# Fourth projection block for set 1's pair swap, four key rows per unit on GpSimd's queue, and a rearranged start, in an attention and FFN layer on eight cores

**Profiler page.** One profiled execution on the slowest core, in us unless ns is written; L12 is line 12 of the kernel. 1 busy time (PEld: TensorE's weight loads), 2 busy tenths in 40 slices (PEclk: granted clock), 3 DMA queues, 4 the chain that ended last, 5 costly groups with the idle time before them and its releaser, 6 DMA issues.

```text
span 173.2 us, 2748 instructions; the slowest of 8 cores (169.9 to 173.2 us)
## 1 busy us (share of the span) xinstructions
PE 150.6 (87%) x853; PEld 101.0 (58%) x853; DVE 121.0 (70%) x447; ACT 108.5 (63%) x199; POOL 81.8 (47%) x122
## 2 busy tenths in 40 slices
PE   3975699978999999979999889799999998999910
PEld 3833487664573465546556446455488776787900
DVE  1458726979545979888886988549849639468880
ACT  2834627694564896976677666766555397874800
POOL 8883017749439772443609692526743380202020
PEclk9999858985557999999999999999999999999975
DMA  3799940335143432431302000000000000000102
GB/s 91 183 236 179 272 167 0 129 76 183 25 178 79 144 95 61 163 72 19 68 11 49 2 0 0 0 6 0 0 0 4 0 0 0 0 2 0 64 4 64
DMA packets 5971, 11.37 MB, mean 66 GB/s; under 512 B 1729, under 2 KB 3522, under 8 KB 5922
## 3 DMA queue, kind: packets, MB, share of 16 engines
q1 hardware_dynamic: 4576, 9.27, 19.2%
q0 software_dynamic: 800, 1.49, 4.0%
q10 hardware_dynamic: 578, 0.40, 0.9%
HBM read 4.60 MB, written 0.52 MB: 30 GB/s over the span
## 4 chain that ended last, share of the span: by engine, by line
PE 44%; DVE 12%; POOL 11%; ACT 11%; issue 10%; DMA 8%; SPq 1%; POOLq 1%; DVEq 0%; ACTq 0%
PE banks L696 8%; PE banks L782 7%; PE banks L742 6%; PE banks L783 6%; PE banks L721 6%; DMA ropes<-rope 4%; ACT probs L967 3%; POOL probs L524 3%; DMA qT_all<-lo_all 2%; DVE banks L1247 2%; POOL qT_all L465 2%; DMA x_sb<-x 2%; DVE work L1305 2%; PE banks L587 2%; ACT alone_all L1033 2%
## 5 line engine op out<-in xcount | busy, mean ns | idle before, releaser
L1247 DVE CUSTOM_DVE_ANT_0 banks<-banks,later 128x128 f32<-128x128 f32 (+3 forms) x128 | 59.6, 517 | 20.7 <-PE banks L696 20.5
L967 ACT ACTIVATE probs<-banks 128x512 f32<-128x512 f32 (+1 forms) x88 | 44.5, 558 | 11.5 <-PE banks L721 10.7
L696 PE MATMUL banks<-alone_all,qT_all 96*128 96x512 f32 (+1 forms) x88 | 40.5, 467 | 4.5 <-DMA qT_all<-lo_all 1.3
L721 PE MATMUL banks<-qT_all,alone_all 104*128 104x128 f32 (+3 forms) x128 | 37.4, 352 | 2.1 <-ACT probs L967 1.2
L524 POOL TENSOR_SCALAR_AFFINE_SELECT probs<-probs 128x512 f32<-128x512 f32 x32 | 20.3, 638 | 34.3 <-ACT probs L967 34.2
L696 PEld LDWEIGHTS banks<-alone_all,qT_all 96*128 96x128 f32 x88 | 18.4, 210 | 23.1 <-DVE rowmax L1247 9.9
L721 PEld LDWEIGHTS banks<-qT_all,alone_all 104*128 104x128 f32 x128 | 24.6, 209 | 6.7 <-ACT probs L967 4.2
L742 PE MATMUL banks<-probs,v_sb 128*32 128x128 f32 (+3 forms) x256 | 24.4, 479 | 0.8 <-POOL probs L524 0.5
L439 POOL TENSOR_TENSOR rstd<-veps,neg_half 128x4 f32<-128x4 f32 x8 | 8.5, 1066 | 25.6 <-DVE veps L1199 25.6
L1247 DVE DVE_READ_ACCUMULATOR2_ANT rowmax<- 128x1 f32 x128 | 17.8, 139 | 0.0
L1033 ACT ACTIVATE alone_all<-banks,scales 128x512 fp32r<-128x512 f32 x15 | 10.4, 690 | 11.1 <-PE banks L783 11.0
(11 more groups left out here) (141 smaller groups left out, 247.7 us busy)
## 6 DMA issues: line engine op xcount, KB each, us to landing
ffn_f<-ffn_w SPq DMA_DIRECT2D x4, 704.0 KB, 14.6
w_hi<-ffn_f SPq DMA_DIRECT2D x4, 704.0 KB, 3.5
work<-work SPq DMA_DIRECT2D x6, 128.0 KB, 2.2
qT_all<-hi_all POOLq DMA_DIRECT2D x12, 64.0 KB, 1.9
alone_all<-hi_all SPq DMA_DIRECT2D x45, 16.0 KB
ropes<-rope SPq DMA_DIRECT2D x2, 256.0 KB, 6.2
out<-x_sb SPq DMA_DIRECT2D x4, 128.0 KB, 2.1
alone_all<-lo_all SPq DMA_DIRECT2D x24, 16.0 KB
```

Source lines behind the costliest of these rows:

```text
L696: nc.tensor.matmul(banks[:, BANK_S + n % SRING, 0:len(heads) * nk], qT[0:QK_ROWS, u % QRING, qt * P:nk], kT[0:QK_ROWS, u % KRING, heads[0] ...
L721: last = nc.tensor.matmul(banks[:, BANK_E + n % ERING, i * nq:(i + 1) * nq], kT[0:SCORE_ROWS, u % KRING, head, kt * P:(kt + 1) * P], qT[0: ...
L967: nc.scalar.activation(probs[:, kt, heads[0]:heads[-1] + 1, 0:nq], banks[:, BANK_E + n % ERING, 0:len(heads) * nq].rearrange("p (h n) -> p ...
L1247: last = nc.vector.tensor_tensor_reduce(score, score, later[:, (TILES - 1 - qt) * P:], 1.0, MASKED, ALU.add, ALU.max, rowmax[:, b, qt, hea ...
```

**Timings so far.**

- time, median of 3 runs: 174.77 us
- profiled execution: 174.96 us
- its span (slowest core, core 2): 173.2 us
- spans of the eight cores: 169.9 to 173.2 us
- busy: PE, PEld, DVE, ACT, POOL: 87%, 58%, 70%, 63%, 47%
- PE idle before the scores of L696 for query rows: 1.3 us
- chain that ended last: PE, DVE, POOL, ACT, issue, DMA: 44%, 12%, 11%, 11%, 10%, 8%

**Task.**

```python
x = L0_attn_x                                   # (16, 512, 128) float32, 16 heads of 8
h = layernorm(x)
qkv = h @ qkv_w.T + qkv_b                       # q, k, v: (b, heads, n, 8)
q, k = apply_rope(q, cos, sin), apply_rope(k, cos, sin)
# apply_rope(t) = t * cos + rotate_half(t) * sin; rotate_half swaps the members of each pair
scores = einsum('bhid,bhjd->bhij', q, k) * 8 ** -0.5      # causal mask
attn = softmax(scores)
y = (attn @ v) @ proj_w.T + proj_b
x = x + layernorm(y)
f = layernorm(x)
f = silu((f @ w1.T) * s1) * ((f @ w2.T) * s2)
f = gelu((f @ h1.T) * t1)
f = gelu((f @ h2.T) * t2)
x = x + layernorm((f @ w3.T) * s3)
```

**Change tried.**

- The weights have a fifth block of columns: set 1's swapped columns. TensorE projects it behind the picking of set 0's first half, in place of four extra matmuls, and ScalarE leaves it with its bias; the two swap DMAs of set 1 go. The swaps of sets 2 and 3 are issued by SyncE behind unit 2's key rows.
- For each of the units 2 to 7, GpSimd issues 4 of the 12 key row DMAs, in front of its 3 query row DMAs; SyncE issues the other 8.
- ScalarE clears all of the values' tiles; GpSimd cleared half of them. The selection matrices are made by four copies for each half of a pair of units, with broadcast reads. The DMAs of the constant rows of the keys move from the start to behind unit 2's rows. Set 0's second low part is taken ahead of the first maxima.
- Extra matmuls in the steps 4 to 14 go from nine to four, and the side work of the first 12 steps is moved by a step or two.

```diff
-EARLY = 12
+EARLY = 13
-POOL_KEY_ROWS = 3
-PROJECTED = 4
+POOL_KEY_ROWS = 4
+PROJECTED = 5
...
-    for step, name in ((6, "xn1"), (8, "set2"), (10, "set3"), (11, "v1")):
+    for step, name in ((7, "xn1"), (8, "set2"), (10, "set3"), (12, "v1")):
...
-WARM_PICKED = 4
-
-WARM_STEPS = {4: 1, 6: 1, 7: 2, 9: 1, 10: 1, 12: 1, 14: 2}
-PICK1_STEP, VALUES0_STEP, UNIT1_STEP = 2, 3, 5
+
+WARM_STEPS = {6: 1, 9: 1, 11: 1, 14: 1}
+PICK1_STEP, VALUES0_STEP, UNIT1_STEP = 2, 4, 3
...
-            sp.wait_ge(set_left, 1)
-            swap_pairs(1)
-            for n in (2, 3):
-                sp.wait_ge(f_empty[f_bank(f"set{n}")], f_uses(f"set{n}"))
-                swap_pairs(n)
             for u in range(2, UNITS):
                 wait_for_set(sp, u // PAIR)
                 wait_for_slot(sp, u)
-                key_rows(sp, u, range(POOL_KEY_ROWS if u == 2 else 0, KEY_ROWS), k_in[u % KRING])
+                key_rows(sp, u, range(POOL_KEY_ROWS, KEY_ROWS), k_in[u % KRING])
+                if u == 2:
+                    for n in (2, 3):
+                        sp.wait_ge(f_empty[f_bank(f"set{n}")], f_uses(f"set{n}"))
+                        swap_pairs(n)
...
                 if part == 0:
-                    pool.wait_ge(swapped_in[n - 1], 16 * 2)
+                    if n == 1:
+                        pool.wait_ge(set_left, 2)
+                    else:
+                        pool.wait_ge(swapped_in[n - 2], 16 * 2)
                     nc.gpsimd.tensor_tensor(main, main, ropes[:, 0, :], ALU.mult).then_inc(rope_pool, 1)
...
-            def query_rows(u):
+            def unit_rows_in(u):
 
                 n, at, _ = unit_rows(u)
                 wait_for_set(pool, n)
-                if u >= QRING:
-
-                    pool.wait_ge(e_full, STEPS * (u - QRING + 1))
+                wait_for_slot(pool, u)
+                key_rows(nc.gpsimd, u, range(POOL_KEY_ROWS), k_in_pool[u % KRING])
                 for part, source in enumerate((hi, hi, lo)):
                     nc.gpsimd.dma_start(qT[ROWS * part:ROWS * (part + 1), u % QRING, :].bitcast(F32),
                                         source[at:at + ROWS, n, :].bitcast(F32)).then_inc(q_in[u % QRING], 16)
...
-            for part in range(4):
+            for part in range(3):
                 rotate(1, part)
-            wait_for_slot(pool, 2)
-            key_rows(nc.gpsimd, 2, range(POOL_KEY_ROWS), k_in_pool)
-            query_rows(2)
+            pool.wait_ge(v_cleared, 3)
+            nc.gpsimd.memset(ones_col[:, 1], 1.0).then_inc(consts_made, 1)
+            rotate(1, 3)
+            unit_rows_in(2)
+            for r in range(KRING):
+                nc.gpsimd.dma_start(kT[QK_ROWS:SCORE_ROWS, r], max_ones).then_inc(max_ones_in, 16)
...
                     if s == STEPS * (u - 1) + QUERY_STEP:
-                        query_rows(u)
+                        unit_rows_in(u)
...
             pick_rows(0)
-            keep_warm(WARM_PICKED)
+
+            pe.wait_ge(rope_dve, 4)
+            nc.tensor.matmul(banks[:, BANK_E + 2], wqkv[:, 4 * P:5 * P], xnT[:], start=True, stop=True).then_inc(set1_full, 1)
...
+            act.wait_ge(set1_full, 2)
+            nc.scalar.activation(raw[:, 0, 1, :], banks[:, BANK_E + 2], ACT.Identity, bias=qkb[:, 3:4]).then_inc(set_left, 1)
```

More of the change, by code:

```diff
@@ L134 @@
 WARM_FIRST = 28
-WARM_PICKED = 4
-WARM_STEPS = {4: 1, 6: 1, 7: 2, 9: 1, 10: 1, 12: 1, 14: 2}
-PICK1_STEP, VALUES0_STEP, UNIT1_STEP = 2, 3, 5
+WARM_STEPS = {6: 1, 9: 1, 11: 1, 14: 1}
+PICK1_STEP, VALUES0_STEP, UNIT1_STEP = 2, 4, 3
 XN0_BANKS = BANK_F, BANK_O
 FIRST_BANKS = (BANK_E, BANK_E + 1), (BANK_E + 2, BANK_S + 2)
-PICK_BANKS = (BANK_F, BANK_E, BANK_O), (BANK_E + 2, BANK_E, BANK_O)
+PICK_BANKS = (BANK_F, BANK_E, BANK_O), (BANK_F, BANK_E, BANK_O)
 UNIT1_BANKS = BANK_E + 1, BANK_O
@@ L176, in build @@
         wproj = sb("wproj", [P, D])
-        qkb = sb("qkb", [P, 3])
+        qkb = sb("qkb", [P, 4])
         vb = sb("vb", [1, D])
@@ L253, in build @@
         ffn_in = sem("ffn_in")
-        swapped_in = [sem(f"swapped_in{n}") for n in range(1, SETS)]
+        swapped_in = [sem(f"swapped_in{n}") for n in range(2, SETS)]
         k_in = [sem(f"k_in{r}") for r in range(KRING)]
         q_in = [sem(f"q_in{r}") for r in range(QRING)]
-        k_in_pool = sem("k_in_pool")
+        k_in_pool = [sem(f"k_in_pool{r}") for r in range(KRING)]
         minus_made = sem("minus_made")
@@ L396, in swap_pairs @@
                 for odd in range(2):
-                    sp.dma_start(swapped[odd::2], main[1 - odd::2]).then_inc(swapped_in[n - 1], 16)
-            sp.wait_ge(set_left, 1)
-            swap_pairs(1)
-            for n in (2, 3):
-                sp.wait_ge(f_empty[f_bank(f"set{n}")], f_uses(f"set{n}"))
-                swap_pairs(n)
+                    sp.dma_start(swapped[odd::2], main[1 - odd::2]).then_inc(swapped_in[n - 2], 16)
             for u in range(2, UNITS):
@@ L479, in gelu_low @@
                                         ALU.subtract).then_inc(gelu_lo, 1)
[L482 to L487, removed]
             nc.gpsimd.memset(all_ones[:], 1.0)
@@ L491, in _, with make_pick @@
             pool.wait_ge(pick_made, 1)
[L492 to L498, removed]
+            def make_pick(g):
+                q_rows, k_rows = (ident_r[:, at + ROWS * g:at + ROWS * (g + 1)].bitcast(F32) for at in (0, P // 2))
+                parts = [pick[:, g, n].rearrange("p (c r) -> p c r", r=ROWS) for n in range(4)]
+                nc.gpsimd.tensor_copy(parts[0][:, 0:2], q_rows.unsqueeze(1).to_broadcast([P, 2, ROWS]))
+                nc.gpsimd.tensor_copy(parts[1][:, 2], q_rows)
+                nc.gpsimd.tensor_copy(parts[2][:, 0::2], k_rows.unsqueeze(1).to_broadcast([P, 2, ROWS]))
+                nc.gpsimd.tensor_copy(parts[3][:, 1], k_rows).then_inc(pick_made, 1)
+            make_pick(0)
+            inverse_root("in0")
+            inverse_root("in1")
+            make_pick(1)
             pool.wait_ge(v_w_in, 16 * 2)
             nc.gpsimd.tensor_copy(vb_parts[:, 0, :], vb[:]).then_inc(vb_split, 1)
-            inverse_root("in1")
-            pool.wait_ge(consts_made, 2)
+            pool.wait_ge(v_cleared, 1)
             nc.gpsimd.memset(ones_col[:, 0], 1.0).then_inc(consts_made, 1)
-            pool.wait_ge(v_cleared, 1)
-            nc.gpsimd.memset(ones_col[:, 1], 1.0).then_inc(consts_made, 1)
             pool.wait_ge(vb_split, 1)
@@ L635, in side @@
                     pe.wait_ge(f_empty[f_bank("xn1")], f_uses("xn1"))
+                    pe.wait_ge(set_left, 2)
                     block = 2 * (int(arg) % 2)
@@ L664, in side @@
                     pe.wait_ge(lo_summed, 2 * W_PIECES)
-                    pe.wait_ge(consts_made, 4)
+                    pe.wait_ge(consts_made, 3)
                     nc.tensor.matmul(bank[:, 0:2 * W_PIECES], all_ones[:], any_lo[:], start=True,
@@ L677, in max_scores @@
                     pe.wait_ge(q_in[u % QRING], 16 * 3 * slot_uses(u))
-                    pe.wait_ge(k_in[u % KRING], 16 * (KEY_ROWS * slot_uses(u) - (POOL_KEY_ROWS if u % KRING == 2 else 0)))
-                    if u == 2:
-                        pe.wait_ge(k_in_pool, 16 * POOL_KEY_ROWS)
+                    pe.wait_ge(k_in[u % KRING], 16 * (KEY_ROWS - POOL_KEY_ROWS) * slot_uses(u))
+                    pe.wait_ge(k_in_pool[u % KRING], 16 * POOL_KEY_ROWS * slot_uses(u))
                 elif n in (0, 3):
@@ L734, in p_v @@
                 if g == 0 and kt == TILES - 1:
-                    pe.wait_ge(consts_made, 3 + batch)
+                    pe.wait_ge(consts_made, 2 + batch)
                     if batch:
@@ L1065, in leave @@
                     act.wait_ge(f_full[b], f_uses(name))
-                    act.wait_ge(consts_made, 4)
                     values(1, banks[:, F_BANKS[b]]).then_inc(f_empty[b], 1)
@@ L1087, in _, with clear_values @@
             act.wait_ge(consts_made, 1)
-            nc.scalar.activation(v_sb[:, 1].rearrange("p t g c -> p (t g c)"),
-                                 later[:, 0:1].to_broadcast([P, TILES * GROUPS * V_COLS]), ACT.Copy).then_inc(v_cleared, 1)
+            def clear_values(b, tiles):
+                dst = v_sb[:, b, tiles[0]:tiles[-1] + 1].rearrange("p t g c -> p (t g c)")
+                nc.scalar.activation(dst, later[:, 0:1].to_broadcast([P, len(tiles) * GROUPS * V_COLS]),
+                                     ACT.Copy).then_inc(v_cleared, 1)
             def clear_keys(r, heads):
@@ L1093, in clear_keys @@
                                             later[0:QK_ROWS, 0:1].unsqueeze(2).to_broadcast([QK_ROWS, len(heads), TOKENS]), ACT.Copy)
-            clear_keys(2, range(PER // 2))
+            clear_values(0, range(TILES))
+            clear_values(1, range(half))
             for n, tokens in enumerate(token_halves):
@@ L1098, in _ @@
                 nc.scalar.activation(xnT[:, tokens], banks[:, XN0_BANKS[n], 0:TOKENS // 2], ACT.Copy).then_inc(xnT0_ready, 1)
+            clear_values(1, range(half, TILES))
```

(10 more changed lines are left out.)

**After the run.** The edit cost 17.2% of the run time.

The kernel took 204.69 us (median of 4 runs, 204.53 to 206.27) for 174.95 us of the kernel before on the same chip: a ratio of 1.172, with a 95% interval of 1.166 to 1.179. The profiled execution has a span of 202.8 us on its slowest core; all eight lie between 197.7 and 202.8 us, with mean granted clocks of 0.859 to 0.869, for 169.9 to 173.2 us and 0.913 to 0.950 before.

The account below looks back on a forecast made before the run. It took a chain over several engines to bound the start and a loop of masking, query row issue, landing and scores the middle; 174.8 - 3.5 + 6 = 177.3 us, predicted as 177.2 us, range 173.0 to 181.0 us.

Parts of the forecast that it names:

- The direction: Whole kernel: slower by over 0.5%, chance 0.65; within 0.5%, 0.10; faster by over 0.5%, 0.25.
- The start gains 3.5 us: Start: rows 2 to 3 us sooner, fewer extra matmuls 1.5 to 2 us; about 4 us, less 0.5 us for set 2's swap.
- TensorE's wait for unit 2's key rows: Start, unit 2's first scores: TensorE's 2.58 us wait on core 3 would be removed.
- The loop loses 1.4 us per unit, 6 us in all: Units 3 to 7: 2.2 us of key row issue before query rows; 1.4 us each for units 4 to 7, 0.5 us unit 3.
- VectorE's banks in hand: Loop: up to three banks in hand when TensorE stalls hide some of the 2.2 us issue, leaving 1.4 us per unit.
- SyncE's shorter list gives nothing back: Loop: no gain from SyncE's fewer key row DMAs, since the query rows arrive last.
- The other side: VectorE's banks and other waits hide most issue: loop costs 1.5 us, start keeps 4 us, 172.3 us; faster by over 0.5%: 0.25.

**Why the prediction was wrong.**

The change made the kernel slower by 30 us, not by the 2.4 us that was forecast, and the time lies outside the range of 173 to 181 us. The direction was right. The main cause is the move of four key row DMAs of each of the units 3 to 7 from SyncE's queue to GpSimd's, ahead of the query rows there: with these alone back on SyncE's queue the kernel took 184.80 us instead of 204.69. The second is the late issue of the constant rows: with it alone back at the start, 194.45 us. With both back, 180.68 us for 174.12 us of before.

- **"The start gains 3.5 us."** It fell, and with the other sign: with both of the above undone the rearranged start cost 6.6 us. The swap by projection did let GpSimd rotate set 1 9.1 us sooner, but ScalarE's high part of it kept its place in ScalarE's order, so GpSimd then stood 12.2 us and the low part began at 32.56 us on core 4 (31.27 us on core 2 before). The prediction had allowed for that order and still counted 2 to 3 us. And the rotation, moved forward, met VectorE's op on a 128x4 tile: 2.86 us for 0.15 us, and TensorE idle for 4.39 us at step 3. That meeting is the step that the prediction did not have. Holding the rotation until that op was done brought 180.68 to 176.38 us, and the median span of the cores to 170.9 us, for 170.5 us before; the first exp scores then started 0.7 us sooner than before on the mean of the cores. One part of the step held: TensorE's wait for unit 2's key rows, 1.3 to 2.6 us on four cores before, was at most 0.41 us with both parts put back.
- **Left out: the constant rows.** The prediction gave their move no term at all. Where they were issued before, at 6.46 us, they landed 8.8 to 12.5 us later and nobody waited. After the move they were issued from 38.24 us on and the last landed at 46.59 us, 6.79 us after its issue, beside the swaps and a copy of 704 KB; TensorE's first exp scores had been due since 36.1 us. That is 10.5 us of standing still on core 4, and 9.0 to 10.3 us on the other seven.
- **"The loop loses 1.4 us per unit, 6 us in all."** The mechanism was right: mask, key row issue, query row issue, flight and scores stand one behind the other, with no slack. The size was too small: with the constants issued early, the key rows on GpSimd cost 13.8 us. The issue is 2.04 us, and all of it reached the end, 2.0 us per unit with the clock kept up, where the prediction let VectorE's banks in hand hide a third. On top came the clock, which had no term: TensorE waits 1.7 to 2.7 us for the rows (core 3, units 5 to 7), its granted clock falls to 0.50, and the steps up to the next mask, which the loop runs through, take longer. Over three units that made 3.2 us per unit on the mean of the cores (13.3 for 10.1 us). With eight matmuls put in that wait it was 12.15 us, and the kernel took 191.18 instead of 194.45 us.
- **"SyncE's shorter list gives nothing back."** True, and it took something: the copies of the weights' high parts, which follow the key rows, moved into the flight of the query rows of two units. Those took 3.86 and 4.97 us to land, for 1.97 us in units with no copy beside them. With the constants early, the unit distance that such a copy falls in was 4.5 us longer than with the key rows on SyncE, the next three 3.2 us each; on the four cores where the rows were issued closest behind the copy it was 15.5 to 17.6 us, on the others 12.7 to 14.6 us. This was read from the traces; no run moved the copies alone, and their cost is part of what the key rows' move cost.
- **The other side** (the loop costs 1.5 us, the start gives 4 us) was wrong in both terms.

The chain after shows 2.04 us of key row issues by GpSimd ahead of 1.02 us of query rows. The Trainium skill, in "DMA: Bandwidth & Descriptors", section "Issuing engines are not separate DMA queues", says that issuing from several engines saves only the sequencer's time. The trace agrees: what the change shared out between two engines was issue time, and here 2.04 us of it per unit were taken from an engine off the critical loop (SyncE) and put on one that is part of it.

Of the 30 us, then: about 6 us are the rearranged start, 4 us the constants and 14 us the key rows, each measured on top of that start, and 6 us appear only when both are there. By the medians of the cores it is 2.5 us instead of 6, and the traces show where: with the key rows on SyncE the units make up 3.2 us of the constants' 9.6 us of delay, with the key rows on GpSimd 0.5 us. The rest is how far the slowest core lies above the others. Of the 6.6 us of the start, 4.3 us went with VectorE's held op. The swap of set 2 issued early again gave 2.0 us in a kernel of its own, within the uncertainty, so its share is not shown.

**What to carry to other kernels.**

Before moving DMA issues between engines, find the loop that sets the period and ask which engine is in it: 2 us of issue on that one counted in every round here (12.15 for 10.12 us), and the wait of TensorE behind them was paid twice, once as the wait and once by the half clock after it (13.29 us). Look also at what stands behind the moved DMAs on their old queue: it moves too, and here large copies came into the flight of short ones. Give each load that is moved a deadline, the first instruction that needs it, and follow the queue ahead of its new place up to what that queue waits for; the transfer that cost nothing early here cost 10 us late. An op moved forward is also moved beside others: look at which engine's short ops it will overlap, and whether a chain hangs on them.

**What the runs showed of the hardware.**

- A VectorE op with two inputs in SBUF (128x4) took 2.85 to 2.86 us on six of the eight cores of the kernel after, where it began some 0.36 us ahead of a row of GpSimd tensor ops on SBUF; it took 0.41 us when it had only short ops beside it, and 0.15 us alone. On core 4 it had begun at 16.05 us, before both long ops of GpSimd, and ended only with the second, so it did not come in between them. On the other two cores it began 0.35 us into the first long op, took 0.92 and 0.95 us and ended with that one (core 1):

```profile
18.21 1.27 POOL L447 TENSOR_TENSOR work<-work,ropes 128x512 f32<-128x512 f32 x1 [0.23 <-ACT work L1114]
...
18.57 0.92 DVE L1428 SCALAR_TENSOR_TENSOR minus<-meanvar,rstd 128x4 f32<-128x4 f32 x1
```

  The maxima, which read a PSUM bank and one tile in SBUF, ran at their usual 0.42 us beside the third long op. The Trainium skill, in "SBUF — State Buffer", section "SBUF: two separate sides", says that such a VectorE op and a GpSimd op that reads SBUF take one shared pair of ports as an exclusive lock for the whole instruction. The trace agrees in kind; that the waiting op let two more ops of the other engine pass on six cores is what these rows add.
- Adding 8 matmuls of 512 columns per unit to TensorE, 40 in all, made a kernel faster by 2 to 3 us, and the granted clock on core 3 from 80 to 110 us rose from 0.89 to 1.00.
- A DMA of 64 KB of constant rows needed 6.79 us beside larger copies, 8.8 to 12.5 us beside the loads of the start, and 2.1 us at best; its size said little on when it would land. Query rows of the same size landed in 1.97 us with no large copy beside them, and in 3.86 and 4.97 us beside one of 704 KB.
